# Attention, last six halves: VectorE adds seven key tiles of exponentials, TensorE sums the eighth with the row sums

## The diff under test

From half 26 on (`LEAN`), VectorE leaves out the add of the eighth key tile. `row_sums` then runs four matmuls over `sums` and four more over the eighth tile's exponentials in its `probs` buffer, into the same bank. ScalarE may write that buffer again once these are done. Nothing else moves.

```diff
+LEAN = -(-max(FILL) // NT)
+
+def adds_until(l):
+
+    hh, j = l // NT, l % NT
+    return ADDS * min(hh, LEAN) + (ADDS - 1) * max(0, hh - LEAN) + (min(j, ADDS - 1) if hh >= LEAN else j)
...
         def row_sums(hh):
-            pe.wait_ge(added, ADDS * (hh + 1))
+            pe.wait_ge(added, adds_until(NT * hh + NT - 1))
             aux_free()
             for h in range(HG):
-                mm = nc.tensor.matmul(aux[h * DH:(h + 1) * DH, :], small["ones"][:], sums[:, h, :], start=True, stop=True)
+                mm = nc.tensor.matmul(aux[h * DH:(h + 1) * DH, :], small["ones"][:], sums[:, h, :], start=True, stop=(hh < LEAN))
+            if hh >= LEAN:
+
+                l = NT * hh + NT - 1
+                pe.wait_ge(exp_done, 2 * l + 2)
+                for h in range(HG):
+                    mm = nc.tensor.matmul(aux[h * DH:(h + 1) * DH, :], small["ones"][:], probs[l % RING][:, h, :], start=False, stop=True)
             mm.then_inc(rs_mm, 1)
...
                 act.wait_ge(pv_mm, l + 1)
-                act.wait_ge(added, ADDS * (l // NT) + max(1, l % NT))
+                act.wait_ge(added, adds_until(l + 1 if l % NT == 0 else l))
+                if l // NT >= LEAN and l % NT == NT - 1:
+                    act.wait_ge(rs_mm, l // NT + 1)
...
         def add(l):
             j, hh = l % NT, l // NT
-            if j == 0:
+            if j == 0 or hh >= LEAN and j == NT - 1:
                 return
...
-                dve.wait_ge(added, hh * ADDS + j - 1)
+                dve.wait_ge(added, adds_until(l - 1))
```

## The computation

```python
def _L0_cond_ref(x, c, ...):              # x: (4, 1024, 512), float32
    ...
    q = rmsnorm(q, gq, hd) * hd ** (-0.5)  # 16 heads of 32
    k = rmsnorm(k, gk, hd)
    attn = jax.nn.softmax(jnp.einsum('bhqd,bhkd->bhqk', q, k), axis=-1)
    o = jnp.einsum('bhqk,bhkd->bhqd', attn, v)
    ...
    x = x + gate_msa[:, None, :] * o
    h = modulate(rmsnorm(x, g2, D), scale_mlp, shift_mlp)
    h = jax.nn.gelu(h @ Wfc1.T + bfc1, approximate=True)
    ...
```

## The kernel as it stood

| what | value |
|---|---|
| median of three runs | 1832.24 us |
| the profiled execution, its own time / its span | 1832.93 us / 1831.1 us |
| TensorE busy over the span | 1733.0 us (95%) |
| VectorE busy over the span | 1089.9 us (60%) |
| ScalarE busy over the span | 920.5 us (50%) |
| one exponential of a pair of heads, ScalarE, 128 x 1024 | 1114 ns, 512 of them |
| one add of VectorE into sums, 128 x 2048 | 2368 ns, 192 of them |
| granted TensorE clock, 850 to 900 us | 1.00 |
| granted TensorE clock, 900 to 950, 950 to 975, 975 to 1000 us | 0.97, 0.93, 0.93 |
| granted TensorE clock, 1000 to 1025 us | 0.80 |
| VectorE busy, 975 to 1000 us | 20.45 us of 25 |
| last half's row sums on TensorE | 999.61 us, 1.06 us long |

### Its profile

One profiled execution on the slowest core, in us unless ns is written; L12 is line 12 of the kernel. 1 busy time (PEld: TensorE's weight loads), 2 busy tenths in 40 slices (PEclk: granted clock), 3 DMA queues, 4 the chain that ended last, 5 costly groups with the idle time before them and its releaser, 6 DMA issues.

```text
span 1831.1 us, 23249 instructions
## 1 busy us (share of the span) xinstructions
PE 1733.0 (95%) x8376; PEld 1155.1 (63%) x8376; DVE 1089.9 (60%) x1323; ACT 920.5 (50%) x1136; POOL 375.6 (21%) x297
## 2 busy tenths in 40 slices
PE   6799998999999999999989799999999999999998
PEld 3455555555555555554323687878788887878786
DVE  5479878888998988878878545232242414132311
ACT  2377666777777777778876432222222222222221
POOL 3100111011000110000022324233242424233331
PEclk8899999999999999999999899999999999999999
DMA  6635544556555555565675201002020101110000
GB/s 224 177 84 158 138 128 118 143 142 157 136 133 136 147 140 134 130 154 139 169 176 168 66 30 53 26 21 57 6 63 17 63 17 52 29 48 26 12 23 23
DMA packets 124418, 176.92 MB, mean 97 GB/s; under 512 B 29568, under 2 KB 45952, under 8 KB 123312
## 3 DMA queue, kind: packets, MB, share of 16 engines
q1 hardware_dynamic: 118928, 159.03, 32.9%
q10 hardware_dynamic: 5408, 16.81, 2.6%
HBM read 124.87 MB, written 50.92 MB: 96 GB/s over the span
## 4 chain that ended last, share of the span: by engine, by line
PE 45%; issue 29%; DVE 11%; POOL 9%; ACT 3%; DMA 3%; SPq 0%; POOLq 0%; ACTq 0%; DVEq 0%
PE scores L481 9%; PE pv L498 9%; PE gemm L556 7%; POOL act_parts L1201 5%; PE scores L1269 5%; DVE sums L756 4%; PE gemm L569 4%; ACT probs L672 3%; PE aux L522 2%; PE pv L1286 2%; PE gemm L1286 2%; POOL y L1199 2%; PE aux L515 1%; DVE raw L781 1%; DVE raw L827 1%
## 5 line engine op out<-in xcount | busy, mean ns | idle before, releaser
L672 ACT ACTIVATE probs<-scores,shift 128x1024 f32<-128x1024 f32 x512 | 549.0, 1114 | 199.1 <-PE scores L481 184.4
L756 DVE TENSOR_TENSOR sums<-sums,probs 128x2048 f32<-128x2048 f32 x192 | 454.6, 2368 | 34.4 <-ACT probs L672 29.9
L481 PE MATMUL scores<-q_stack,k_stack 128*128 128x512 f32 x1024 | 358.4, 435 | 15.4 <-issue 9.0
L1269 PE MATMUL scores<-w_hi,act_parts 128*128 128x512 f32 x1024 | 318.8, 393 | 3.9 <-POOL act_parts L1201 3.9
L481 PEld LDWEIGHTS scores<-q_stack,k_stack 128*128 128x128 f32 x1024 | 173.5, 189 | 212.6 <-issue 116.0
L1201 POOL TENSOR_TENSOR act_parts<-act_full,act_parts 128x512 fp32r<-128x512 f32 x128 | 171.5, 1340 | 504.1 <-ACT act_parts L1146 486.9
L498 PE MATMUL pv<-probs,v 128*32 128x512 f32 x2048 | 254.3, 605 | 0.4 <-ACT probs L672 0.4
L1269 PEld LDWEIGHTS scores<-w_hi,act_parts 128*128 128x128 f32 x1024 | 191.4, 189 | 43.0 <-POOL act_parts L1201 4.3
L1269 PE MATMUL scores<-w_lo,act_parts 128*128 128x512 f32 x512 | 199.9, 390 | 0.0
L1339 DVE TENSOR_TENSOR y_next<-pv,p_bias 128x512 f32<-128x512 f32 x28 | 19.3, 690 | 293.3 <-PE pv L1241 293.3
L1146 ACT ACTIVATE act_parts<-act_full 128x512 fp32r<-128x512 f32 x128 | 80.9, 632 | 224.7 <-PE scores L1269 223.7
(11 more groups left out here) (151 smaller groups left out, 1951.3 us busy)
## 6 DMA issues: line engine op xcount, KB each, us to landing
parts_scratch<-parts SPq DMA_DIRECT2D x64, 512.0 KB, 2.9
k_stack<-parts_scratch SPq DMA_DIRECT2D x128, 256.0 KB, 5.0
q_stack<-parts_scratch SPq DMA_DIRECT2D x128, 256.0 KB, 5.0
xt<-in_x SPq DMA_DIRECT2D x32, 256.0 KB, 3.3
inverse<-inverse_scratch SPq DMA_DIRECT2D x128, 64.0 KB, 2.1
heads_out<-o_out SPq DMA_DIRECT2D x32, 256.0 KB, 5.1
out<-result SPq DMA_DIRECT2D x32, 256.0 KB, 2.0
heads<-heads_out SPq DMA_DIRECT2D x28, 256.0 KB, 3.7
```

What stands on the lines that cost most here:

```text
L481: mm = nc.tensor.matmul(scores[p][:, i, :], k_stack[s][:, h, j * P:(j + 1) * P], q_stack[half][:, h, :], start=True, stop=True)
L672: nc.scalar.activation(probs[L % RING][:, 2 * p:2 * p + 2, :], scores[p][:], ACT.Exp, bias=small["shift"][:]).then_inc(exp_done, 1)
L756: nc.vector.tensor_tensor(sums[:], a[:], probs[l % RING][:], ALU.add).then_inc(added, 1)
L1269: mm = nc.tensor.matmul(acc[t], act_parts[m % 2][:, b, t * P:(t + 1) * P], w2[a][:, m, :], start=(m == 0 and i == 0), stop=(m == NM - 1 an ...
```

## Timing with the edit

About level: a run takes 0.41% less time than it did.

The changed kernel takes 1824.3 us (median of six runs, 1822.2 to 1827.1) against 1832.54 us (six runs, 1829.49 to 1833.42). The ratio is 0.9959, with a 95% interval from 0.9946 to 0.9972: 8.2 us or 0.4% less. So the two traces lie further apart than the medians.

What follows compares the result with a forecast made beforehand. In the last six halves TensorE and ScalarE pace each other, with TensorE stopping for VectorE's last add. Waits 10.1 plus clock 4.9 less matmuls 5.7 make 9.3 us less: 1823 us, range 1819 to 1829.

Steps and rivals of the forecast that it cites:

- TensorE's standing still: Last six halves: five row sums' waits for VectorE's last add, 10.1 us together, were expected to go whole.
- the shorter sum: Half 30: without the eighth add, adds end at 974.33 us, before TensorE is ready for the row sums at about 975.5.
- The second term: Halves behind the last three waits: the granted clock stays up, saving 1.6 us in each, 4.9 us.
- The price: Four more matmuls in each row sums, counted whole: 5 times 0.95 us and once more before the projection, 5.7 us.
- The strongest way to a slower kernel: Adds drift later or the wait moves to another engine; only the price stays, near 1838 us; slower by over 0.2%: 0.04.
- the forecast's sum: Whole kernel: 10.1 us of waits plus 4.9 of clock less 5.7 of price, 9.3 us less, near 1823 us.

## Looking back

### Why the prediction was right, and where its sizes were off

The forecast was 1823 us, in a range of 1819 to 1829; measured were 1824.3 us, against 1832.54 before, and 1825.48 against 1833.5 in a second set of runs.

The main cause is TensorE's standing still. Once in each of five of the last six halves its row sums waited for VectorE's add of the eighth key tile, 2.20, 0.30, 2.80, 2.62 and 2.20 us, 10.1 us together. In the changed kernel they don't wait at all, as forecast. The forecast had read for one half only that the shorter sum would be there in time; there it now is 2.9 us early, but in the half before it only 0.15 us. That it is this dependence and not VectorE's work is shown by a run: with an add of the same size put back into the changed kernel at the same place, with no other engine waiting for it, the time was 1823.53 us, 8.6 us below the kernel before. And a run in which all adds stayed and only the eighth's place changed, ahead of the output of the half before, took 1826.32 us against 1832.17; its waits were 4.9 us in place of 10.1.

So the waits were not the add's length alone. In front of the first three the add stood behind an output that waited 0.71, 0.29 and 2.79 us for the reciprocals to come back from DRAM. In front of the last two the output waited for nothing, but the three adds ahead of it had taken 9.78 and 8.88 us in place of 7.08. The prediction named none of this. Its sum was right without it, since leaving out the add takes away the whole wait, whatever the add stood behind.

The second term, 4.9 us for a clock that stays up once TensorE doesn't stop, was right in kind and in size in the traces. The granted clock had fallen behind the last three waits (0.91 over each of three 20 us windows); each time that cost 1.6 us. Row sums of 1.70 us became 1.06 us again, and the windows show 1.00 throughout. Added matmuls are not what keeps the clock up. With the matmuls added and the waits left in, the windows showed 0.91, 0.91 and 0.84. With the waits gone and no matmul added (the eighth tile left out of the sum) they showed 1.00. The Trainium skill, "TensorE: Matmul & The Clock Gate", section "What's actually happening", says that the gate has two settings, 1.2 and 2.4 GHz, and that activity is what releases the lower one. The trace agrees: one weighing of four matmuls takes 0.97 us from its start to the next instruction's in the fast stretches, and 1.88 us right behind the 2.80 us wait.

The price, four more matmuls in each of six row sums, was sized at 0.95 us for each four and is 0.86 in the trace. As a loss of time it is less regular. Four more matmuls in each row sums with the waits left in cost 3.8 us in the medians, with an interval from 1.5 to 5.3 us; in that trace TensorE's later arrival let the waits shrink by 1.5 us in sum, and the low clock cost 0.9 us more. Leaving these matmuls out of the changed kernel gained nothing in the medians of four runs each (1825.49 against 1825.48 us), too few to exclude a gain of some microseconds. Its trace is 1.3 and 2.2 us shorter than the two of the changed kernel. Over the five halves it gains 1.8 us where five times 0.86 is 4.3, and 2.0 us of waits for transfers stand in the rest. The step that no row was read for is this one: what stands next behind the wait that is removed.

The strongest way to a slower kernel that the forecast named, that the wait turns into one for another engine, did not come in the changed kernel, but it is near. Moving the row sums one step later, with all adds kept, ended the waits for the sum, and TensorE waited 7.7 us for the output of the half before instead; 5.3 us were left as gain.

In the first pair of traces the gain is 10.7 us, 1.4 more than the 9.3 of the forecast's sum. Of that 0.5 is from the cheaper matmuls (6 times 0.09). The other 0.9 came at the start of the MLP, behind a store that took 1.0 us longer in the trace of before than in the changed kernel's; whether that is the change or scatter stays open. In the medians the gain is 8.2 and 8.0 us, and the first has an interval from 5.1 to 9.9. So it is in part luck that the forecast lies within 1.3 us of the median: its price was too high by 0.5 us, the 0.9 us were not in its sum, and the timed runs show 2.5 us less than the traces. Both profiled executions of the changed kernel were among the fastest of their sets. In the second set the three slower runs have a mean granted clock of 0.984, 0.986 and 0.984, and the profiled one 0.986, so the clock alone does not tell them apart. Where the 2 to 4 us go by which a median run lies above the profiled one stays open, as no trace of such a run was taken; waits for transfers, which came and went between the traces (0.9 us for keys in one of two traces of the same kernel), are a guess.

### What to carry to other kernels

When a profile puts a wait down to an instruction, look also at what that instruction stood behind on its own engine: here an output, up to 2.79 us late for a transfer, stood ahead of the add that TensorE needed, and a swap of the two cut the waits from 10.1 to 4.9 us and won 5.9 us (the changed kernel's gain is 8 us) without touching the work. A short stop of TensorE can cost more than its length, so add the low-clock stretch behind it before a fix is priced. And before the last microsecond of price is argued over, ask which wait stands next: removing 5.2 us of matmuls from the changed kernel shortened its trace by 1.3 to 2.2 us and its median not at all.

### What the runs showed of the hardware

The clock does not follow the length of a stop alone. In the last halves, over all traces here, it had fallen behind TensorE's stops of 2.00, 2.22, 2.56, 2.62, 2.63, 2.73, 2.80 and 4.63 us, and had not behind those of 1.38 us and less. Of two stops of 2.20 us in the kernel before, one was followed by row sums at full speed (1.06 us) and one by slow ones (1.36 us). Nor is the cost one size: 1.6 us each in the kernel before, but 2.8 us behind the 2.56 us stop, where twice the row sums' matmuls followed and took 3.64 us in place of 1.92.

VectorE's adds slow down beside GpSimd. Three adds took 7.08 us alone and 9.79 us in the changed kernel from 936.95 us on, while GpSimd ran these:

```profile
934.85 3.15 POOL L1173 TENSOR_TENSOR z<-y,z 128x512 fp32r<-128x512 f32 x1 [2.90 <-ACT z L1085]
939.52 1.77 POOL L1173 TENSOR_TENSOR z<-y,z 128x512 fp32r<-128x512 f32 x1 [1.53 <-ACT z L1085]
941.25 3.34 POOL L1179 TENSOR_TENSOR result<-gate,p_bias 128x512 f32<-128x512 f32 x1
```

The Trainium skill, "SBUF — State Buffer", section "SBUF: two separate sides", has the two engines share a pair of ports that is locked for a whole instruction when a VectorE operation with two SBUF inputs meets a GpSimd operation that reads SBUF. The trace agrees in that both sides stretch: GpSimd's subtraction of the same shape took 1.28 us at 923.76 us, with VectorE idle, and 3.15 us here. In the kernel before, such slow adds (9.78 and 8.88 us for three) were also part of the last two long waits; with the eighth add moved ahead of the output, 2.22 and 1.31 us of them were left.
